# Writing out the loop of a convolution-and-routed-FFN block, and taking its FFN steps in pairs

## The edit

The loop of three periods is written out as single periods, so that image numbers and semaphore values are constants. TensorE takes steps s and s+1 together: both first products, the jobs of slots 2s and 2s+1, both second products, the jobs of slots 2s+2 and 2s+3. ScalarE's cast waits for the second product that last read its buffer. Most of the places in `AT` move by up to a few steps.

```diff
 AT = {
-    ("XT", "PE"): (-2, 6.5, 14.5, 22.5),
+    ("XT", "PE"): (-1.5, 6.5, 14, 22.5),
-    ("YT", "PE"): (12, 19.5, 28.5, 36),
+    ("YT", "PE"): (12.5, 20, 28.5, 35.5),
-    ("N2", "PE"): (-53, -51, -47, -45, -43, -38.5, -36.5, -35),
+    ("N2", "PE"): (-52.5, -51, -46.5, -44.5, -42.5, -38.5, -37.5, -35),
-    ("LF", "PE"): (-34.5,),
+    ("LF", "PE"): (-33,),
     ("TK", "PE"): (-31, -29, -27.5, -26.5, -25.5, -24, -21.5, -20.5),
     ("RANK1", "PE"): (-19.5,),
-    ("SE1", "PE"): (-56.5,),
+    ("SE1", "PE"): (-57.5,),
     ("SE2", "PE"): (-55.5,),
-    ("XC", "PE"): (-70, -69.5, -66.5, -65, -64.5, -63, -59, -58),
+    ("XC", "PE"): (-70.5, -69.5, -66.5, -65, -65, -63, -59, -58),
...
@@ run
-            peeled = (N_FULL - 1) % TURN + 1
-            for b in range(FIRST_FULL, FIRST_FULL + peeled):
+            for b in range(FIRST_FULL, FIRST_FULL + N_FULL):
                 period(Period(b, b % TURN, FULL, tail, used))
                 used += len(full.uses)
-            b0 = FIRST_FULL + peeled
-            with eng.Fori(0, (N_FULL - peeled) // TURN) as i:
-                for k in range(TURN):
-                    b = nc.snap(i * TURN + (b0 + k), engines=[eng.engine], min_val=b0 + k,
-                                max_val=FIRST_FULL + N_FULL - 1)
-                    period(Period(b, (b0 + k) % TURN, FULL, tail, used + k * len(full.uses)))
@@ TensorE
             def period(p):
                 ffn = 0 in p.offsets
-                for s in range(STEPS):
+                for s in range(0, STEPS, 2):
                     if ffn:
                         first_product(p, s)
-                    for job in p.jobs("PE", 2 * s):
+                        first_product(p, s + 1)
+                    for job in p.jobs("PE", 2 * s) + p.jobs("PE", 2 * s + 1):
                         stage(p, job)
-                    if s < LAG and -1 in p.offsets:
-                        second_product(*p.image(-1), STEPS + s - LAG)
-                    if s >= LAG and ffn:
-                        second_product(*p.image(0), s - LAG)
-                    for job in p.jobs("PE", 2 * s + 1):
+                    for n in (s, s + 1):
+                        if n < LAG and -1 in p.offsets:
+                            second_product(*p.image(-1), STEPS + n - LAG)
+                        if n >= LAG and ffn:
+                            second_product(*p.image(0), n - LAG)
+                    for job in p.jobs("PE", 2 * s + 2) + p.jobs("PE", 2 * s + 3):
                         stage(p, job)
@@ ScalarE
                     if ffn:
                         act.wait_ge(s_g, STEPS * p.b + s + 1)
+                        if s >= HI_RING:
+                            act.wait_ge(s_mm2, products(p.b, s - HI_RING))
+                        elif later(p.b, 1):
+                            act.wait_ge(s_mm2, products(p.b - 1, STEPS + s - HI_RING))
                         nc.scalar.copy(g_hi[s % HI_RING][:], fresh[:]).then_inc(s_ghi, 1)
```

More of the change, by code:

```diff
@@ L30 @@
 AT = {
[17 rows of a table removed]
[17 rows of a table added]
     ("TK", "DVE"): (-32, -30, -28, -27, -27, -25, -24, -21),
     ("TK", "PE"): (-31, -29, -27.5, -26.5, -25.5, -24, -21.5, -20.5),
[1 row of a table removed]
[1 row of a table added]
     ("RANK1", "PE"): (-19.5,),
[8 rows of a table removed]
-    ("NORM", "ACT"): (-72, -71, -68, -67, -66, -64.5, -61, -60),
-    ("SE1", "DVE"): (-58,),
-    ("SE1", "PE"): (-56.5,),
-    ("SE1", "ACT"): (-57.5,),
-    ("SE2", "DVE"): (-56.5,),
[8 rows of a table added]
+    ("NORM", "ACT"): (-72, -71, -68, -67, -65.5, -63.5, -60.5, -60),
+    ("SE1", "DVE"): (-59,),
+    ("SE1", "PE"): (-57.5,),
+    ("SE1", "ACT"): (-58,),
+    ("SE2", "DVE"): (-57,),
     ("SE2", "PE"): (-55.5,),
-    ("SE3", "DVE"): (-56,),
+    ("SE3", "DVE"): (-56.5,),
     ("SE3", "ACT"): (-55.5,),
-    ("SE4", "DVE"): (-54.5,),
-    ("XC", "PE"): (-70, -69.5, -66.5, -65, -64.5, -63, -59, -58),
+    ("SE4", "DVE"): (-55.5,),
+    ("XC", "PE"): (-70.5, -69.5, -66.5, -65, -65, -63, -59, -58),
     ("XC", "ACT"): (-71, -69, -67, -65.5, -65, -63.5, -59.5, -59),
```

## What the kernel has to compute

```python
x = x + conv(ln_c(x), ...)          # pooled gate, then max of two affine maps per channel
t = to_tokens(x)                    # (32, 4096, 256)
t = t + ffn(ln_t(t), ...)
# ffn, for each image:
weights = x @ wr + br
_, idx = top_k(weights, 2048);  sel_idx = idx[:, :2047]
h = gelu(sel @ w1 + b1)             # 256 -> 1024
y = (h @ w2 + b2) * w_sel           # 1024 -> 256
return zeros.at[sel_idx].set(y) + x
```

## Baseline

| what | value |
|---|---|
| median of 3 runs | 4097.9 us (4097.3 to 4102.24) |
| profiled execution: time, span | 4094.91 us, 4092.8 us |
| TensorE busy over the span | 3880.7 us (95%) |
| ScalarE / VectorE busy over the span | 3476.9 us (85%) / 3391.2 us (83%) |
| 2000 to 3000 us: TensorE / ScalarE / VectorE busy | 984.24 / 884.60 / 866.80 us |
| same stretch: granted TensorE clock | 0.99 of full speed |
| chain that ended last, TensorE / ScalarE / VectorE / issue | 71 / 13 / 7 / 6% |

### Its profile

One profiled execution on the slowest core, in us unless ns is written; L12 is line 12 of the kernel. 1 busy time (PEld: TensorE's weight loads), 2 busy tenths in 40 slices (PEclk: granted clock), 3 DMA queues, 4 the chain that ended last, 5 costly groups with the idle time before them and its releaser, 6 DMA issues.

```text
span 4092.8 us, 83796 instructions
## 1 busy us (share of the span) xinstructions
PE 3880.7 (95%) x23620; PEld 3172.4 (78%) x23620; DVE 3391.2 (83%) x9195; ACT 3476.9 (85%) x6978; POOL 1600.1 (39%) x1541
## 2 busy tenths in 40 slices
PE   3499999999999999999999999999999999999998
PEld 2378888778878887887888788778878887888877
DVE  6788888888878888887889788888878888888743
ACT  4689989888989888998888889878989888989765
POOL 0333344443334443334443244433334443344441
PEclk8699999999999999999999999999999999999999
DMA  5445445535445445445445445535445445444330
GB/s 163 129 164 164 154 142 185 163 129 179 143 137 182 156 143 170 146 141 179 154 142 179 135 144 184 161 131 180 142 138 181 156 143 163 152 140 160 126 99 31
DMA packets 436235, 614.81 MB, mean 150 GB/s; under 512 B 42688, under 2 KB 314754, under 8 KB 435740
## 3 DMA queue, kind: packets, MB, share of 16 engines
q1 hardware_dynamic: 362012, 473.43, 36.2%
q0 software_dynamic: 73728, 135.56, 9.2%
HBM read 339.15 MB, written 337.64 MB: 165 GB/s over the span
## 4 chain that ended last, share of the span: by engine, by line
PE 71%; ACT 13%; DVE 7%; issue 6%; POOL 1%; DMA 1%; SPq 0%; DVEq 0%; ACTq 0%; POOLq 0%
PE psum L602 28%; PE psum L590 28%; PE psum L476 12%; ACT T L641 4%; PE psum L545 2%; ACT branch L665 2%; ACT g L710 2%; ACT g_hi L716 1%; ACT T L649 1%; POOL x_table L443 1%; DVE g_lo L963 1%; DVE X L863 1%; DVE stats L818 1%; ACT T L632 1%; DVE stats L811 1%
## 5 line engine op out<-in xcount | busy, mean ns | idle before, releaser
L443 POOL DMA_INDIRECT x_table<-T,index x1024 | 1082.4, 1057 | 550.6 <-issue 547.7
L455 POOL DMA_INDIRECT out<-rows x512 | 516.5, 1009 | 1938.7 <-DVE rows L946 1625.2
L963 DVE TENSOR_TENSOR g_lo<-g,g_hi 128x512 fp32r<-128x512 f32 x1024 | 695.7, 687 | 292.9 <-ACT g_hi L716 252.9
L710 ACT ACTIVATE g<-psum,fb 128x512 f32<-128x512 f32 x1024 | 715.0, 698 | 226.7 <-DVE g_lo L963 127.8
L590 PE MATMUL psum<-xs_hi,w_hi 128*128 128x512 f32 x2048 | 858.2, 419 | 26.6 <-issue 24.7
L602 PE MATMUL psum<-g_hi,w_hi 128*128 128x512 f32 x2048 | 849.0, 415 | 25.5 <-issue 19.3
L590 PE MATMUL psum<-xs_lo,w_hi 128*128 128x512 f32 x2048 | 808.7, 395 | 0.0
L590 PE MATMUL psum<-xs_hi,w_lo 128*128 128x512 f32 x2048 | 806.6, 394 | 0.0
L602 PE MATMUL psum<-g_hi,w_lo 128*128 128x512 f32 x2048 | 805.9, 393 | 0.0
L602 PE MATMUL psum<-g_lo,w_hi 128*128 128x512 f32 x2048 | 802.6, 392 | 0.0
L716 ACT CAST g_hi<-g 128x512 fp32r<-128x512 f32 x1024 | 644.2, 629 | 14.3
(11 more groups left out here) (113 smaller groups left out, 5714.8 us busy)
## 6 DMA issues: line engine op xcount, KB each, us to landing
T<-x_tokens SPq DMA_DIRECT2D x256, 512.0 KB, 6.5
X<-x SPq DMA_DIRECT2D x256, 512.0 KB, 4.9
out<-T SPq DMA_DIRECT2D x256, 512.0 KB, 5.4
rows<-x_table SPq DMA_DIRECT2D x128, 520.0 KB, 4.2
x_table<-T,index POOLq DMA_INDIRECT x1024
out<-rows POOLq DMA_INDIRECT x512, 2.5
T<-ffn_w SPq DMA_DIRECT2D x2, 1024.0 KB, 6.9
cw<-conv_w SPq DMA_DIRECT2D x2, 128.0 KB, 4.2
```

The source lines that it names most:

```text
L443: pool.indirect_dma_start(x_table[q], IndirectOffsetOnAxis(ap=index[:, j:j + 1], axis=0), T[q][:, j, :], None, bounds_check=CHOSEN - 1, oo ...
L455: pool.indirect_dma_start(out, IndirectOffsetOnAxis(ap=row_id, axis=0), rows[k][:, i, 0:C], None, bounds_check=ROWS - 1, oob_is_err=False) ...
L710: nc.scalar.activation(fresh[:], h_ps[s % 2][:], ACT.Gelu_apprx_tanh, bias=fb1[:, h:h + 1]).then_inc(s_g, 1)
L963: nc.vector.tensor_tensor(g_lo[place(q, s, LO_RING)][:], g[place(q, s, G_RING)][:], g_hi[s % HI_RING][:].bitcast(F32), ALU.subtract).then_ ...
```

## Expected

TensorE was taken to bound the kernel. From 4098 us, 31 less for fewer breaks, 35 less for the written-out loop and 20 more for new waits gave 4052 us, range 4010 to 4100.

## Measured

New time over old: 1.0142, so slower.

The changed kernel takes 4158.24 us (median; 4155.62 to 4159.43) against 4099.73 us before: ratio 1.0142, 95% interval 1.0124 to 1.0159. The prediction was 4052 us with a range of 4010 to 4100.

A forecast was written before the change was run, and what follows sets the result against it.

The forecast's parts named there:

- The bound, TensorE: From 2000 to 3000 us TensorE was taken to set the pace: busy 984 us, against ScalarE's 885 and VectorE's 867.
- The breaks: First matmuls of products behind job groups on TensorE cost 93 us; job slots drop from 33 to 22, saving some 31.
- The loop: TensorE's issue stalls, 44 us, were taken for the loop's jump and refetching; writing it out should save say 35 us.
- The new waits: Paired jobs want four places in three PSUM banks; about five pairs a period, 0.1 to 0.2 us each, lose about 20.
- the argument that the distance from a first product to its GELU's deadline does not shrink: Between first product and GELU's deadline, two first and two second products still lie, so that time does not shrink.
- The cast's new wait: ScalarE's cast waits for a second product; this should mostly be over when ScalarE arrives; no separate size given.
- My strongest case for the other side: Five job pairs, with the cast's wait, each stall TensorE 0.6 us: 96 us over 32 periods, ending at 4128; slower given 0.12.

## Looking back

### Why the prediction was wrong

**The outcome.** The change is two changes against each other. Writing out the loop, done alone, took the kernel from 4096.4 to 4009.6 us, 87 us less. Pairs on TensorE with the new places then took it from there to 4158.2 us, 149 us more. The cause is that TensorE waits for ScalarE at fixed points in each of 31 periods: by distances between matmul starts 5.2 us a period, against 0.7 in the written-out kernel with single steps and old places, and a period takes 124.0 us against 119.3. Neither half of this second change is harmless by itself: with the loop written out, the new places cost 141 us with single steps, and pairs cost 287 us with the old places. One of the waits was taken out by a run, and I had not seen it: the pairing puts the last second product of a chunk of 512 tokens right ahead of the first of the next, which writes the same two PSUM banks (those of the FFN's result y), so TensorE stands 0.43 us until ScalarE has emptied them, four times a period. With one first product moved in between, the changed kernel took 4105.5 us, 53 us less.

**The bound, TensorE: right for the kernel before, and time that TensorE waits is paid in full.** Against the kernel with the loop alone written out, the waits of a period grew by 4.5 us and the period by 4.7 us. After the change the pace is no longer TensorE's alone: the chain that ended last runs through ScalarE for 35% of the span, against 13% before.

**The breaks, forecast at 31 us less: they cost nothing to begin with.** I read the longer duration of a product's first matmul behind transposes (419 against 395 ns) as lost time. The starts tell otherwise. In TensorE's timeline of the kernel before:

```profile
2023.03 1.03 PE L476 MATMUL psum<-ident,T 128*128 128x128 f32 x8
2023.82 0.48 PE L602 MATMUL psum<-g_hi,w_hi 128*128 128x512 f32 x1
2024.13 0.40 PE L602 MATMUL psum<-g_lo,w_hi 128*128 128x512 f32 x1
```

From the first transpose to the second matmul of the product it is 1.10 us. Eight transposes at their usual distance of 0.109 us and one matmul at 0.2275 us make 1.10 us. The product's first matmul starts early, overlaps the last transpose and is listed as longer for that reason. There was nothing to save, whatever the number of breaks, and whole periods bear this out: less its waits, a period takes 118.6 us with single steps and the old places (119.3 - 0.7) and 118.8 us after the change (124.0 - 5.2), though the jobs stand in 33 places there and in 22 here.

**The loop, forecast at 35 us less: the mechanism was right, the size was not.** I took TensorE's waits that the profile puts down to issue, 44 us at most. The loop written out alone gave 87 us. Each of eight jumps costs two stalls (3.5 and 2.9 us in one of them; 50 us over all, with 6 us that the profile puts down to VectorE), and behind these some twelve matmuls start 0.43 instead of 0.23 us apart at the lower clock, which is busy time in the profile. The periods say it at once: 119.6 us without, 122.8 and 125.7 us on the two sides of a jump, 79 us over the 27 periods of the loop. The Trainium skill, "Runtime: NRT & Kernel Launch", section "Instruction fetch mechanics", says that a taken branch to code outside the fetched window stalls the engine until it is fetched, and that this is a reason to write loops out. The trace agrees on the stall, with 3.5 us, and the runs on the advice, with 87 us; that it is the fetch, no run here shows.

**The new waits, forecast at 20 us more: 149 us.** I looked for them in one kind of place, job pairs that want four of three shared banks, and priced what was left of each at 0.1 to 0.2 us. Three things were missed; over 31 periods the distances give 53, 41 and 69 us for them, against 22 us of such waits in the kernel with the loop alone written out. The first is second products back to back on y's banks, as said. The second is GELUs: the argument that the distance from a first product to its GELU's deadline does not shrink counted products alone, and left out ScalarE's own jobs; where two copies of pooled chunks stand ahead of the GELU, the first products of steps 3 and 7 wait 0.71 and 0.60 us. The third is that the waits of the transposes were larger than assumed, 0.18 to 0.89 us each, some for a bank, one for the normalisation, to which ScalarE comes late. The cast's new wait was judged rightly: from 1000 to 3000 us no cast waits for a second product. My strongest case for the other side, five job pairs a period that each stall TensorE by 0.6 us, had the size of a wait about right but looked for it in the same one kind of place, and ended at 4128 us.

**What was not settled.** 96 of the 149 us remain between the kernel with the first product moved in between (4105.5 us) and the one with the loop alone written out (4009.6 us). The waits behind them are named by the trace, but no run separates the order's share from the table's. The two interact: with the old places pairs cost 287 us more than single steps, with the new ones nothing clear (4158.2 against 4150.5 us, timed apart, with overlapping intervals). And one place of ScalarE, a normalisation, moved half a step earlier, made the changed kernel 27 us slower: it removed a wait of 0.89 us a period and made waits of 1.90 us, since ScalarE's casts, which now came behind the normalisation, held a shared bank longer.

### What to carry to other kernels

Price a pipelined engine's breaks and waits by the distances between starts, not by durations or listed idle time: here durations made a cost of 93 us out of nothing, and idle time showed 0.27 us where 0.43 was lost. When an order is regrouped, go through every buffer that two neighbours now share: a result bank that was safe with other work in between became a wait of 0.43 us four times a period. And time a large change's independent halves by themselves, as here a gain of 87 us lay hidden under a loss of 149.

### What was not expected of the hardware

A loop's jump stalled TensorE twice, 3.5 us and then 2.9 us six matmuls later, and the granted clock fell to its lower level, 1.2 GHz, afterwards (0.55 over 3.4 us of busy TensorE), so that a jump with its surroundings cost over 9 us (122.8 + 125.7 - 2 x 119.6, the periods on its two sides). VectorE was held by 3.5 us at the same jump.
